# Tanh of the attention scores in two halves, with a signal for each half

## The edit

Each tanh runs as two instructions, each over half of the heads, with its own wait for scores and its own signal. TensorE computes the scores of a unit in two halves of two groups: the first half waits for the first half of the tanh before it, then comes the value product of unit u - 3, then the second half of the scores, then the tasks. Within a half of a diagonal unit the two wide matmuls (256 columns) run together and then the four narrow ones. All counts of the two semaphores are doubled.

```diff
@@ -74,6 +74,7 @@
 LAID, HALVED = 1, 2
 POOLED = (1, 2, 3)
 EAGER = (3, 4, 9, 39, 43, 44, 45, 46)
+SPLIT = tuple(range(72))
 ACTED = 3
 PRING = 4
 HALF = P // 2
@@ -407,7 +408,7 @@
                 if t >= CROSSED:
                     sp.wait_ge(turned, moved(t) - 32)
                     if t >= QRING:
-                        sp.wait_ge(scores_ready, LAST[t - QRING] + 1)
+                        sp.wait_ge(scores_ready, 2 * LAST[t - QRING] + 2)
                     sp.dma_start_transpose(qT[:, t % QRING], combos[:, t % 2, 0:H].rearrange("p h s d -> p (h s d)"))\
                         .then_inc(turned, 16)
                     sp.wait_ge(turned, moved(t) - 16)
@@ -659,7 +660,7 @@
 
             def exp(u):
                 pr = used(probs[:, u % PRING], u)
-                act.wait_ge(tanh_done, u + 1)
+                act.wait_ge(tanh_done, 2 * u + 2)
                 nc.scalar.activation(pr, pr, ACT.Exp, scale=SOFT_CAP).then_inc(exp_done, 1)
 
             for task in PLAN[-1]:
@@ -667,11 +668,18 @@
             for u in range(NU + 1):
 
                 if u < NU:
-                    act.wait_ge(scores_ready, u + 1)
                     if u >= PRING:
                         act.wait_ge(pv_done, u - PRING + 1)
-                    nc.scalar.activation(used(probs[:, u % PRING], u), used(scores[:], u), ACT.Tanh, scale=SCORE_SCALE)\
-                        .then_inc(tanh_done, 1)
+                    pr, sc = used(probs[:, u % PRING], u), used(scores[:], u)
+                    if u in SPLIT:
+                        mid = pr.shape[1] // 2
+                        for a in range(2):
+                            act.wait_ge(scores_ready, 2 * u + a + 1)
+                            nc.scalar.activation(pr[:, mid * a:mid * a + mid], sc[:, mid * a:mid * a + mid], ACT.Tanh,
+                                                 scale=SCORE_SCALE).then_inc(tanh_done, 1)
+                    else:
+                        act.wait_ge(scores_ready, 2 * u + 2)
+                        nc.scalar.activation(pr, sc, ACT.Tanh, scale=SCORE_SCALE).then_inc(tanh_done, 2)
                 if u and u - 1 not in EAGER:
                     exp(u - 1)
                 if u in EAGER:
@@ -700,11 +708,12 @@
 
                 return next(task for task in USES if task[0] == "turn" and task[1] <= t < task[1] + task[2])
 
-            def score(u):
+            def score(u, a):
                 s, kb = UNITS[u]
                 kt = s - s % TB + kb
-                if u == 0:
+                if u == 0 and a == 0:
                     pe.wait_ge(early_read, EARLY)
+                    pe.wait_ge(causal_ready, 1)
                 if u == FIRST[s] and s < HALVED:
                     pe.wait_ge(cross_read_act, s + 1)
                 if u == FIRST[s] and s < CROSSED:
@@ -712,23 +721,24 @@
                 if u == FIRST[s] and s >= CROSSED - 1:
                     pe.wait_ge(turned, moved(s))
                 if u:
-                    pe.wait_ge(tanh_done, u)
+                    pe.wait_ge(tanh_done, 2 * u - 1 + a)
+                groups = range(G // 2 * a, G // 2 * a + G // 2)
                 if kb < s % TB:
-                    for g in range(G):
+                    for g in groups:
                         last = nc.tensor.matmul(scores[:, R * g:R * g + R, :], kT[:, kt, g, :],
                                                 qT[:, s % QRING, R * g:R * g + R, :], start=True, stop=True)
                 else:
-                    if u == 0:
-                        pe.wait_ge(causal_ready, 1)
                     hi, lo = packed(scores[:])
                     bank = scores[:].rearrange("p (g r) q -> p g (r q)", g=G)
-                    for g in range(G):
+                    for g in groups:
                         nc.tensor.matmul(bank[:, g, 0:PACK], idb[:], causal_bf[:], start=True, stop=False,
                                          skip_group_check=True)
-                    for g in range(G):
+                    for g in groups:
                         q = qT[:, s % QRING, R * g:R * g + R]
                         nc.tensor.matmul(hi[:, g], kT[:, kt, g, :], q[:, :, HALF:P], start=False, stop=False,
                                          skip_group_check=True)
+                    for g in groups:
+                        q = qT[:, s % QRING, R * g:R * g + R]
                         for k in range(2):
                             last = nc.tensor.matmul(lo[HALF * k:HALF * k + HALF, g], kT[:, kt, g, 0:HALF],
                                                     q[:, R // 2 * k:R // 2 * k + R // 2, 0:HALF], start=False, stop=True,
@@ -923,9 +933,13 @@
             stay_warm(WARM)
             for u in range(-1, NU + LAG):
                 if 0 <= u < NU:
-                    score(u)
+                    score(u, 0)
+                    if u - 1 not in SPLIT:
+                        score(u, 1)
                 if u >= LAG:
                     value(u - LAG)
+                if u - 1 in SPLIT and u < NU:
+                    score(u, 1)
                 for task in PLAN.get(u, ()):
                     do(task)
```

## The computation

```python
xn = _layernorm(x)
x = x + _L0_attn_ref(xn, ...) + _L0_ffn_ref(xn, ...)
# in _L0_attn_ref, after projection, RMS norm and rotary turn of q and k:
k = jnp.repeat(k.transpose(0, 2, 1, 3), H // G, axis=1)
v = jnp.repeat(v.transpose(0, 2, 1, 3), H // G, axis=1)
att = jnp.einsum('bhqd,bhkd->bhqk', q, k) / math.sqrt(D)
att = jnp.where(causal[None, None], att, -jnp.inf)
att = SOFT_CAP * jnp.tanh(att / SOFT_CAP)
att = jax.nn.softmax(att, axis=-1)
y = jnp.einsum('bhqk,bhkd->bhqd', att, v)
return y @ Wo.T + bo
```

## The kernel as it stood

| | |
|---|---|
| time, median of 3 runs | 323.96 us (320.84 to 328.59) |
| the profiled execution: time, span | 323.21 us, 321.2 us |
| ScalarE (ACT) busy | 255.7 us (80%) |
| TensorE (PE) busy | 263.0 us (82%) |
| VectorE (DVE), GpSimd (POOL) busy | 201.4 us (63%), 165.9 us (52%) |
| tanh, L673, 72 instructions | 128.6 us busy, 33.4 us idle before them |
| exp, L663, 72 instructions | 130.5 us busy, 0.1 us idle before them |
| value product of full units, L757, 1792 matmuls | 62.1 us busy |
| chain that ended last | ACT 37%, PE 32%, issue 15%, DVE 9%, DMA 5% |

### Profiler output for the unedited kernel

How to read it: one execution, slowest core, us unless ns; L and a number is a source line. 1 busy time by engine, 2 the same in 40 slices (tenths; PEclk the granted TensorE clock), 3 DMA queues, 4 the chain that set the end, 5 groups by cost and what they waited for, 6 DMA issues and landing times.

```text
span 321.2 us, 9466 instructions
## 1 busy us (share of the span) xinstructions
PE 263.0 (82%) x3925; PEld 167.7 (52%) x3966; DVE 201.4 (63%) x507; ACT 255.7 (80%) x164; POOL 165.9 (52%) x276
## 2 busy tenths in 40 slices
PE   7594778689789897799978998999897788887775
PEld 6272454346555564455645655666554455554453
DVE  2699687484835979568599477777624364805424
ACT  2331476479899999997999787977989999999970
POOL 5648205869892454562788859374302330055550
PEclk9987799969999999999999999999999999979998
DMA  7400013306200540443516400015200000000222
GB/s 255 157 4 3 1 22 18 70 15 122 43 2 0 85 87 6 88 89 67 92 18 88 88 2 2 2 37 90 48 2 3 2 2 2 2 2 3 108 80 78
DMA packets 38942, 15.13 MB, mean 47 GB/s; under 512 B 35506, under 2 KB 37620, under 8 KB 38900
## 3 DMA queue, kind: packets, MB, share of 16 engines
q1 hardware_dynamic: 37664, 13.51, 20.4%
q10 hardware_dynamic: 1236, 1.01, 1.0%
HBM read 3.24 MB, written 2.10 MB: 17 GB/s over the span
## 4 chain that ended last, share of the span: by engine, by line
ACT 37%; PE 32%; issue 15%; DVE 9%; DMA 5%; ACTq 1%; POOL 0%; DVEq 0%; POOLq 0%
ACT probs L663 22%; ACT probs L673 15%; PE oacc L757 6%; PE scores L718 4%; PE scores L726 4%; PE scores L730 4%; PE scores L733 4%; DMA xs<-x 2%; DMA qT<-combos 2%; PE bank L858 2%; PE bank L794 2%; DVE combos L1010 1%; PE bank L805 1%; PE bank L822 1%; PE bank L844 1%
## 5 line engine op out<-in xcount | busy, mean ns | idle before, releaser
L673 ACT ACTIVATE probs<-scores 128x2048 f32<-128x2048 f32 (+1 forms) x72 | 128.6, 1786 | 33.4 <-PE scores L733 22.1
L663 ACT ACTIVATE probs<-probs 128x2048 f32<-128x2048 f32 (+1 forms) x72 | 130.5, 1820 | 0.1
L718 PE MATMUL scores<-qT,kT 128*128 128x512 bf16 x183 | 50.2, 387 | 27.7 <-ACT probs L673 25.5
L757 PE MATMUL oacc<-probs,val 128*32 128x128 f32 x1792 | 62.1, 280 | 2.0 <-ACT probs L663 2.0
L757 PEld LDWEIGHTS oacc<-probs,val 128*32 128x32 f32 x1792 | 46.6, 111 | 22.5 <-issue 16.0
L718 PEld LDWEIGHTS scores<-qT,kT 128*128 128x128 bf16 x224 | 18.7, 99 | 47.5 <-ACT probs L673 31.8
L494 POOL TENSOR_TENSOR sq<-raw 128x640 f32<-128x640 f32 x6 | 8.0, 1333 | 40.7 <-DVE raw L1100 32.0
L1010 DVE COPY combos<-parts 128x768 bf16<-128x768 bf16 (+1 forms) x94 | 25.5, 332 | 0.0
L605 POOL TENSOR_TENSOR big<-chosen,delta 128x256 f32<-128x256 bf16 x16 | 9.3, 612 | 27.6 <-DVE delta L1267 27.6
L726 PE MATMUL scores<-causal_bf,idb 128*128 128x384 bf16 x64 | 13.8, 339 | 10.4 <-ACT probs L673 5.1
L580 POOL TENSOR_TENSOR big<-xn,chosen 128x1024 f32<-128x1024 f32 x4 | 8.2, 2038 | 22.4 <-DVE ysl L1201 12.5
(11 more groups left out here) (176 smaller groups left out, 501.8 us busy)
## 6 DMA issues: line engine op xcount, KB each, us to landing
xs<-x SPq DMA_DIRECT2D x3, 512.0 KB, 7.5
out<-xs SPq DMA_DIRECT2D x3, 512.0 KB, 2.7
val_low<-val SPq DMA_DIRECT2D x16, 32.0 KB, 1.8
out<-xs SPq DMA_DIRECT2D x4, 128.0 KB, 2.0
wproj_sb<-wproj SPq DMA_DIRECT2D x1, 384.0 KB, 4.1
xs<-x SPq DMA_DIRECT2D x1, 256.0 KB, 3.4
xs<-x ACTq DMA_DIRECT2D x1, 256.0 KB, 7.7
wo_sb<-wo ACTq DMA_DIRECT2D x1, 256.0 KB, 7.0
```

Of the source, the lines that this page charges most:

```text
L663: nc.scalar.activation(pr, pr, ACT.Exp, scale=SOFT_CAP).then_inc(exp_done, 1)
L673: nc.scalar.activation(used(probs[:, u % PRING], u), used(scores[:], u), ACT.Tanh, scale=SCORE_SCALE)\
L718: last = nc.tensor.matmul(scores[:, R * g:R * g + R, :], kT[:, kt, g, :], qT[:, s % QRING, R * g:R * g + R, :], start=True, stop=True)
L757: last = nc.tensor.matmul(acc, val[:, kt, g, :], probs[:, u % PRING, R * g + r, :], start=False, stop=(u == LAST[s]), skip_group_check=True)
```

## Measured

Change in run time: -2.8%.

| | before | after |
|---|---|---|
| time, median of 4 runs | 323.05 us (320.84 to 328.59) | 313.06 us (312.73 to 313.61) |
| ratio to before | 1 | 0.9715, 95% interval 0.9654 to 0.9776 |
| the profiled execution's span | 321.2 us | 310.7 us |
| TensorE busy | 263.0 us | 251.3 us |
| ScalarE busy | 255.7 us | 260.0 us |

The account below looks back on a forecast made before the run. The prediction took ScalarE to set the pace from 66 to 310 us; its terms, 6.6 - 6.6 - 5 - 1.5 = -6.5 us, gave 317.5 us, range 312 to 323.

Parts of the forecast that it names:

- 33 us of idle time ahead of the tanh: ScalarE's waits before the tanh: 22.1 us behind diagonal scores and 11.2 us behind full ones, about half before 66 us.
- Grouping the diagonal matmuls by width saves TensorE a little and adds no term: In diagonal scores on TensorE, sorting matmuls by width was claimed to save a little and was given no time.
- The diagonal gaps behind 66 us: ScalarE's waits for diagonal scores after 66 us, 8.3 us in all; computing in halves was to win 6.6 us.
- The cost of 72 more instructions: Fixed cost on ScalarE of the extra tanh instructions: 8.6 us in all, 6.6 us of it wholly on the path.
- The 0.12 us: Claimed fixed cost per ScalarE instruction, from tanh-to-exp spacings of 1.76 us for 2048 columns and 1.35 us for 1536.
- about 55 units without a gap: Units where ScalarE has no gap, so the extra tanh instruction lies wholly on the path: 6.6 us together.
- The full gaps: ScalarE's waits for full scores after 66 us, 8.5 us, caused by TensorE coming late from other tasks; 5 us taken as gain.
- the danger that the prediction had named: Value product ahead of the second half delays it whenever TensorE comes late; gaps stay, fixed cost remains: up to 331 us.
- The start: ScalarE's gaps before 66 us, 16.5 us in five gaps, where first projections and rotations set the start; 1.5 us taken as gain.

## Review

### Why the prediction was right in sign and size, and wrong in its reason

**The main cause.** The kernel became faster mainly because the wide matmuls (128 columns of weights) and the narrow ones (64 columns) of a diagonal unit no longer alternate. A change between the two shapes cost TensorE 0.115 us on average. With 7 changes a diagonal score took 2.28 us, longer than the 1.9 us exp that runs beside it, and ScalarE, which sets the pace, stood idle. The grouping alone, put into the kernel before, took 311.34 us, ratio 0.9666 (0.961 to 0.9722), which is the whole gain of the change (0.9715, 0.9654 to 0.9776). Halving the tanh and the scores without the grouping took 317.62 us, ratio 0.9866 (0.9814 to 0.9917). So each closes part of the same gap, and the shares depend on the order of counting: on top of the halves the grouping is worth about 1.5%, on top of the grouping the halves bring nothing that was measured.

**What bounds the kernel: right.** The prediction said that ScalarE sets the pace and that its 33 us of idle time ahead of the tanh are what there is to win. The wait there fell from 33.3 to 17.8 us. These 15.5 us less the 3.3 us of extra instructions make 12.2 us. The span of the profiled execution fell by 10.5; 0.75 us of the difference is a longer stretch behind the last exp, and about 1 us isn't accounted for.

**"Grouping the diagonal matmuls by width saves TensorE a little and adds no term": wrong, and this is the step that failed.** A sign of it was in the trace of the kernel before. On the diagonal, the starts of one group of heads and of the next lay 0.39 us apart. The four matmuls of the mask, 384 columns each, took 0.65 us up to the next start, 0.42 ns a column; at that rate one wide matmul of 256 and two narrow ones of 128 columns would take 0.22 us, an estimate. Grouped, the same three took 0.23 us. Alone the grouping saves 0.69 us of a diagonal score (2.28 to 1.59 us) and 11 us of the kernel, some 9 of them at the same granted clock.

**The diagonal gaps behind 66 us, taken at 6.6 of 8.3 us by the early release: the size came out, but only with the part that had no term.** The changed kernel has 1.4 us left of them, a gain of 6.9; the grouping alone leaves 1.05 us. The halves with early release but without the grouping leave 4.1 us, a gain of 4.2. So the early release does work, by less than was taken. In the changed order it is also needed: with both halves waiting for the whole tanh the kernel took 322.18 us, where the value product pushes the second half out. But this repairs what the order itself brings in.

**The cost of 72 more instructions, taken at 6.6 us: twice too high.** Two tanh instructions in place of one, with nothing else changed, cost +2.9 us (1.2 to 4.7). In the spacing of starts it is 0.05 us for a full and 0.03 us for a diagonal tanh. The 0.12 us came from a line through the spacings for 2048 and 1536 columns, far from the point where it was read off: 0.01 us of rounding in their difference moves it by 0.04 us. What else makes it too large isn't shown. The count of about 55 units without a gap doesn't fit either: 25 of the 72 tanh instructions waited for scores, which leaves 47. The Trainium skill, "Perfetto Trace Analysis", section "Optimizing Scalar/DVE Operations", states an overhead of about 51 ns for a ScalarE operation on PSUM. The trace agrees for the full tanh, 0.05 us; for the diagonal one it shows less, 0.03 us.

**The full gaps, taken at 5 us because TensorE fills its wait with the value product and reaches its tasks 1 us earlier: too high, and not shown.** They fell by 2.6 us (8.5 to 5.9 behind 66 us). With the value product put back behind both halves they were 7.3 us, but that kernel took 311.93 us, ratio 0.9675 (0.9602 to 0.9748), so no time was lost. In one place where TensorE is late, the product ahead of the second half takes back most of what the first half won: gaps of 1.28 and 0.46 us against one of 1.82. This is the milder form of the danger that the prediction had named.

**The start, taken at 1.5 us: too low.** The gaps before 66 us fell from 16.5 to 10.5 us, by 6 us. With the grouping alone they fell to 12.6, with the halves alone to 12.8. Part of this goes with the clock. The last diagonal score before 66 us took 3.2 us in the kernel before, mostly at 1.2 GHz (granted clock 0.50 from 63 to 66 us); in the kernel with the grouping alone it took 1.85 us and began at 2.4 GHz (1.00 from 59 to 60 us, 0.61 from 60 to 61). How much of the 6 us is shape changes, how much the clock, and how much the projections and transfers that follow earlier was not tried.

**The number itself was partly luck.** The cost was taken 3.3 us too high and the start 4.5 us too low, the gain in the full gaps 2.4 us too high, so the errors partly cancelled. Of a forecast of -6.5 us, -9 to -10 were measured, near the better end of the range, and "faster by over 2%", which happened, had been given slightly less chance (0.45) than "within 2%" (0.48). The kernel that the forecast really described, the halves with no gain from the grouping, took 317.62 us, 4.3 us (2.7 to 6.0) less than before.

### What to carry to other kernels

When one unit of work is longer than what hides it, look first at what it is made of: matmuls of two weight shapes that alternated cost about the same time at each change here, and sorting them by shape cost nothing, as their results don't depend on the order. Splitting a producer and its consumer into halves hid part of the same gap at a price in instructions, so measure the plain shortening alone before crediting the hand-over. A change of several parts needs each part run by itself: the part given no term here was the one that paid most.

### What the runs showed of the hardware

- A change between matmuls with 128 and with 64 weight columns took TensorE 0.115 us on average, at a granted clock of 1.00: the same 4 wide and 8 narrow matmuls behind the mask took 2.28, 1.82 and 1.59 us in all with 7, 3 and 1 changes. In the timeline it shows as a wider spacing of the starts, with no wait for another engine beside it. The weight load shows it too: grouped, the wide weights begin to load 0.16 us ahead of their matmul (245.32 and 245.48 us), while the narrow ones behind a change begin together with theirs (246.00 and 246.01 us), after 0.21 us idle. The Trainium skill, "TensorEngine Tiling (Array Packing)", section "Key Properties", states that "changing tiling mode (not just tile) drains the TensorE". By that rule each of these changes is a drain. The traces agree in that each change cost time; they don't tell whether a drain or the weights loaded late is what costs it.
- Halving a ScalarE tanh of 2048 columns cost 0.05 us by the spacing of starts (1.76 to 1.81 us), although the records of the two halves, 1.02 us each, add up to 0.16 us more than the one of 1.88 us. The records overlap (the exp after the full tanh begins 1.81 us behind its start, ahead of the end of its records), so starts are what counts here.
